# Graph attention on one core: queries as three bf16 parts a node, spread to edges through ranges of 42 nodes

**Profile.** How to read it: one execution, slowest core, us unless ns; L and a number is a source line. 1 busy time by engine, 2 the same in 40 slices (tenths; PEclk the granted TensorE clock), 3 DMA queues, 4 the chain that set the end, 5 groups by cost and what they waited for, 6 DMA issues and landing times.

```text
span 2111.5 us, 35080 instructions
## 1 busy us (share of the span) xinstructions
PE 1514.5 (72%) x10434; PEld 1363.0 (65%) x10434; DVE 1726.1 (82%) x2897; ACT 803.2 (38%) x1889; POOL 1491.4 (71%) x1580
## 2 busy tenths in 40 slices
PE   6677777777767777777668677677777777777764
PEld 5576666666666666666667566666666666766752
DVE  6687777787777887888888888898888888998996
ACT  1123322333333333333333343344444444544446
POOL 0377777777777777777777777777777777777750
PEclk9899999999999999999998999998999999999985
DMA  8877777777666666666666666766777777767741
GB/s 284 304 215 231 223 218 232 218 222 229 197 212 205 188 215 203 197 215 201 200 215 197 208 214 196 223 209 198 224 217 230 218 222 234 225 218 237 217 143 51
DMA packets 231807, 449.01 MB, mean 213 GB/s; under 512 B 42082, under 2 KB 151752, under 8 KB 218974
## 3 DMA queue, kind: packets, MB, share of 16 engines
q1 hardware_dynamic: 156304, 241.36, 34.7%
q0 software_dynamic: 75312, 205.36, 33.0%
HBM read 404.57 MB, written 41.99 MB: 211 GB/s over the span
## 4 chain that ended last, share of the span: by engine, by line
POOL 39%; issue 25%; DVE 21%; DMA 10%; PE 2%; ACT 2%; DVEq 0%; SPq 0%; POOLq 0%; ACTq 0%
POOL kv L784 38%; DMA kv<-kv_tab,src_all 9%; DVE kve L1494 5%; DVE hot_en L1552 4%; DVE prod L1505 2%; DVE logit L1514 2%; POOL kv_spare L784 1%; DVE logit L1592 1%; DMA xt_buf<-xT 1%; DVE wv L1542 1%; PE q_all L908 1%; DVE logit L1612 1%; ACT wt_ps L1168 1%; DVE kve L1489 1%; DVE tab_buf L1385 1%
## 5 line engine op out<-in xcount | busy, mean ns | idle before, releaser
L784 POOL DMA_INDIRECT kv<-kv_tab,src_all x1498 | 1420.6, 948 | 480.2 <-issue 432.5
L1494 DVE TENSOR_TENSOR kve<-kv,e_ps 128x768 f32<-128x768 f32 (+1 forms) x392 | 419.0, 1083 | 202.4 <-DMA kv<-kv_tab,src_all 202.2
L908 PE MATMUL q_all<-q_win,hot_ne 128*128 128x128 f32 x3136 | 454.2, 306 | 49.9 <-DVE prod L1505 49.2
L908 PEld LDWEIGHTS q_all<-q_win,hot_ne 128*128 128x128 f32 x3136 | 428.4, 219 | 74.0 <-issue 73.8
L1020 PE MATMUL sum_ps<-wv,hot_en 128*128 128x136 f32 x3136 | 412.8, 283 | 72.8 <-ACT logit L1188 38.9
L1168 ACT ACTIVATE wt_ps<-logit,used_b 128x64 f32<-128x64 f32 x196 | 62.3, 318 | 1054.4 <-DVE logit L1514 535.5
L1020 PEld LDWEIGHTS sum_ps<-wv,hot_en 128*128 128x128 f32 x3136 | 382.2, 191 | 86.9 <-ACT logit L1188 46.1
L893 PE MATMUL e_ps<-we,ea 128*128 128x128 f32 x1568 | 249.5, 311 | 175.0 <-DVE kve L1494 167.0
L893 PE MATMUL e_ps<-we,tab_buf 128*128 128x128 f32 x1568 | 241.4, 304 | 149.2 <-DVE kve L1494 148.1
L893 PEld LDWEIGHTS e_ps<-we,ea 128*128 128x128 f32 x1568 | 216.0, 214 | 203.8 <-DVE kve L1494 131.3
L893 PEld LDWEIGHTS e_ps<-we,tab_buf 128*128 128x128 f32 x1568 | 209.4, 208 | 177.2 <-DVE kve L1494 104.5
(11 more groups left out here) (151 smaller groups left out, 1009.3 us busy)
## 6 DMA issues: line engine op xcount, KB each, us to landing
ea<-eaT SPq DMA_DIRECT2D x49, 1024.0 KB
row_b<-rel_row SPq DMA_DIRECT2D x98, 512.0 KB
tab_buf<-eaT SPq DMA_DIRECT2D x49, 1024.0 KB
kv<-kv_tab,src_all POOLq DMA_INDIRECT x1498
q_win<-q_tab SPq DMA_DIRECT2D x252, 64.0 KB
sum_tab<-sums SPq DMA_DIRECT2D x251, 59.5 KB
kv_tab<-tab_buf SPq DMA_DIRECT2D x33, 384.0 KB, 3.9
logit<-sum_tab SPq DMA_DIRECT2D x49, 136.0 KB
```

The costliest lines, as they stand in the source:

```text
L784: pool.indirect_dma_start(out=head_rows(q) if u == t == 0 else kv[:, s, t, :], out_offset=None, in_=kv_tab[:, :], in_offset=bass.IndirectO ...
L908: mm = pe.matmul(q_ps[u][:, t * P:(t + 1) * P], hot_ne[:, 2 * par + u, t * P:(t + 1) * P], q_win[:, 2 * par + min(u, parts(q) - 1), :], st ...
L1494: dve.tensor_tensor(kve[:, s, a:TILES_G, :, :], kv[:, s, a:TILES_G, :].rearrange("p t (a c) -> p t a c", a=2), e4[:, a:TILES_G, :, :].to_b ...
```

**Starting point.**

- time, median of 3: 2112.72 us (2109.76 to 2113.82)
- the profiled execution: 2113.38 us, span 2111.5 us
- PE / PEld busy: 1514.5 / 1363.0 us (72% / 65%)
- DVE busy: 1726.1 us (82%)
- ACT busy: 803.2 us (38%)
- POOL busy: 1491.4 us (71%)
- granted clock of PE, mean: 0.924
- DMA, mean: 213 GB/s

**Reference program.**

```python
q = (x @ Wq + bq);  k = (x @ Wk + bk);  v = (x @ Wv + bv)   # (N, 8, 16)
e = edge_attr @ We                                           # (E, 8, 16)
alpha = einsum('ehd,ehd->eh', q[dst], k[src] + e) / sqrt(16)
attn  = segment_softmax(alpha, dst)
out   = segment_sum(attn[:, :, None] * (v[src] + e), dst)
# then, per node: gate between out and x @ Wskip + bskip, layer norm, relu, residual, layer norm
```

**Patch.** Each f32 query is stored as three bf16 values: its rounding, the rounding of what is left, and the rest. A node is thus three rows of 128 bf16 values in `q_tab`. A range of 42 nodes fills 126 rows of the contraction; each range serves 256 edges, so a pair has four ranges and loads each with its own transfer from a node number of its own. The one-hot has the three rows of a node set, and is bf16. ACT and DVE take turns to split the queries, for the first 1,536 nodes in the table stage and for the others within the loop. Two reductions over `dst` now go by 256 edges, and the flag also asks that no range is wider than 42 nodes. PE's waits for the node units are each made once per value instead of in every step.

```diff
-        q_tab = nc.dram_tensor("q_tab", (ROWS, C), F32).ap()
+        q_tab = nc.dram_tensor("q_tab", (ROWS, QC), BF16).ap()      # QC = 3 * C
+        q_parts = q_tab.rearrange("n (k c) -> (n k) c", c=C)
-        q_win = sb("q_win", [P, 4, C])
-        hot_ne = sb("hot_ne", [P, 4, EDGES_G])
+        q_win = sb("q_win", [P, 2 * QUARTERS, C], BF16)
+        hot_ne = sb("hot_ne", [P, 4, EDGES_G], BF16)
+        q_made = sb("q_made", [P, 4, 2, Q_PARTS, C], BF16)
...
@@ SP, table stage @@
             for r in range(TAB_ROUNDS):
                 table_store(r)
-                if r < Q_ROUNDS:
-                    sp.dma_start(ahead_rows[:, r:r + 1, :], q_ahead[...]).then_inc(ahead_st, 16)
+                if r == 11:
+                    sp.wait_ge(qleft_ok, 3)
+                    for k in range(Q_ROUNDS):
+                        sp.dma_start(ahead_rows[:, k:k + 1, :], ahead3[...]).then_inc(ahead_st, 16)
@@ SP, loop @@
             def load_queries(q):
+                firsts_of = [sp.value_load(dst_all[0:1, q * TILES_Q + 2 * k:q * TILES_Q + 2 * k + 1], ...)
+                             for k in range(QUARTERS)]
...
-                for u in range(parts(q)):
-                    sp.dma_start(q_win[:, 2 * (q % 2) + u, :], q_tab[bass.ds(nodes[2 * q + u], P), :]
+                for k in range(QUARTERS):
+                    sp.dma_start(q_win[0:Q_ROWS, QUARTERS * (q % 2) + k, :], q_parts[bass.ds(firsts_of[k] * Q_PARTS, Q_ROWS), :]
                                  ).then_inc(qw_ld[q % 2], 16)
@@ PE @@
                 for t in range(TILES_G):
-                    mm = pe.matmul(q_ps[u][:, t * P:(t + 1) * P], hot_ne[:, 2 * par + u, t * P:(t + 1) * P],
-                                   q_win[:, 2 * par + min(u, parts(q) - 1), :], start=True, stop=True)
+                    mm = pe.matmul(q_ps[u][:, t * P:(t + 1) * P], hot_ne[0:Q_ROWS, 2 * par + u, t * P:(t + 1) * P],
+                                   q_win[0:Q_ROWS, QUARTERS * par + 2 * u + t // 2, :], start=True, stop=True)
...
             def queries_and_skips(q):
-                if seen["xr"]:
+                if seen["xr"] > met["xr"]:
                     pe.wait_ge(xr_ev, seen["xr"])
+                    met["xr"] = seen["xr"]
@@ ACT @@
                 act.activation(dist_ne[:, :], row_b[...], ACT.Abs,
-                               bias=neg_id[:, :]).then_inc(disten_ok, 1)
+                               bias=neg_id[:, :], scale=float(Q_PARTS)).then_inc(disten_ok, 1)
...
+            def query_high(r):
+                k = r - Q_AHEAD
+                act.wait_ge(qrow_ev, k + 1)
+                if k >= 4:
+                    act.wait_ge(qrow_st[r % 4], 16 * len(range(r - 4, Q_AHEAD - 1, -4)))
+                n = q_blocks(r)
+                act.copy(q_made[:, r % 4, 0:n, 0, :], q_full[:, r % 2, 0:n, :]).then_inc(qcast_ok, 1)
+            def query_middle(r):
+                act.wait_ge(qleft_ok, 2 * (r - Q_AHEAD) + 4)
+                n = q_blocks(r)
+                act.copy(q_made[:, r % 4, 0:n, 1, :], q_full[:, r % 2, 0:n, :]).then_inc(qcast_ok, 1)
@@ DVE, table stage @@
-            for r in range(7):
+            for r in range(6):
                 table_rows(r)
+            dve.wait_ge(qcast_ok, 1)
+            dve.tensor_tensor(q_ahead[:, :, :, :], q_ahead[:, :, :, :], ahead3[:, :, :, 0, :], ALU.subtract
+                              ).then_inc(qleft_ok, 1)
...
             for r in range(7, 10):
                 table_rows(r)
+            dve.wait_ge(qcast_ok, 2)
+            dve.tensor_tensor(ahead3[:, :, :, 2, :], q_ahead[:, :, :, :], ahead3[:, :, :, 1, :], ALU.subtract
+                              ).then_inc(qleft_ok, 1)
@@ DVE, loop @@
+            def query_rest(r):
+                dve.wait_ge(qcast_ok, 2 * (r - Q_AHEAD) + 3)
+                n = q_blocks(r)
+                dve.tensor_tensor(q_full[:, r % 2, 0:n, :], q_full[:, r % 2, 0:n, :], q_made[:, r % 4, 0:n, 0, :],
+                                  ALU.subtract).then_inc(qleft_ok, 1)
+            def query_low(r):
+                dve.wait_ge(qcast_ok, 2 * (r - Q_AHEAD) + 4)
+                n = q_blocks(r)
+                dve.tensor_tensor(q_made[:, r % 4, 0:n, 2, :], q_full[:, r % 2, 0:n, :], q_made[:, r % 4, 0:n, 1, :],
+                                  ALU.subtract).then_inc(qleft_ok, 1)
@@ DVE, the flag @@
-            dve.tensor_tensor(over[:, :], highs[:, :], group_next, ALU.subtract).then_inc(gap_ok, 1)
+            dve.tensor_tensor(over[:, 0, :], highs[:, :], quarter_next, ALU.subtract).then_inc(gap_ok, 1)
+            dve.scalar_tensor_tensor(over[:, 1, :], highs[:, :], float(1 - Q_NODES), quarter_base, ALU.add, ALU.subtract
+                                     ).then_inc(gap_ok, 1)
```

More of the change, by code:

```diff
@@ L52 @@
 HALF = PAIRS // 2
-EDGE_ROWS = 9
+EDGE_ROWS = 13
+QUARTERS = 4
+QUARTER = 256
+Q_NODES = 42
+Q_ROWS = 126
 BLOCK = 4
@@ L76 @@
 BIAS_K = 3
+Q_PARTS = 3
+QC = Q_PARTS * C
 STAGES = ("xr", "seen", "gate", "keep", "mix", "inv1", "off1", "unit", "turn", "bend", "lift", "back", "rows", "spread", "inv2",
@@ L229, in build @@
         edge_f = sb("edge_f", [FP, EDGE_ROWS, FK])
-        highs = sb("highs", [HALF, 4])
-        over = sb("over", [HALF, 4])
+        highs = sb("highs", [HALF, 8])
+        over = sb("over", [HALF, 2, 8])
         gaps = sb("gaps", [FP, 2, FK])
@@ L250, in build @@
         g_q = kv[:, 0, 1, 0:C]
+        g_q3 = kv[:, 0, 2, 0:QC // 2].bitcast(BF16)
         g_ea = ea[:, 0, 0:P]
@@ L254, in build @@
         g_dst_f = prod[:, 1, P:2 * P]
-        g_same = hot_ne[:, 0, 0:P]
-        g_apart = hot_ne[:, 0, P:2 * P]
-        g_before = hot_ne[:, 0, 2 * P:3 * P]
+        g_same = hot_en[:, 0, 0, :]
+        g_apart = hot_en[:, 0, 1, :]
+        g_before = hot_en[:, 0, 2, :]
         g_own = kve[:, 0, :, :, :].rearrange("p t a c -> p (t a) c")
@@ L274, in build @@
         dst_rows_f = logit[0:HALF, 2 * PAIR:4 * PAIR]
-        group_base = edge_f[0:HALF, 5:7, :].rearrange("p a k -> p (a k)")
-        group_next = edge_f[0:HALF, 7:9, :].rearrange("p a k -> p (a k)")
+        quarter_base = edge_f[0:HALF, 5:9, :].rearrange("p a k -> p (a k)")
+        quarter_next = edge_f[0:HALF, 9:13, :].rearrange("p a k -> p (a k)")
         carve = [0]
@@ L317, in build @@
         xq = xt_buf[:, :, :].rearrange("p s n -> p (s n)")[:, 0:4 * UW].rearrange("p (s n) -> p s n", s=4)
-        q_made = tab_buf[:, :, :, :].rearrange("p s b c -> p (s b c)")[:, 0:4 * UW].rearrange(
-            "p (s b c) -> p s b c", s=4, c=C)
+        tab_flat = tab_buf[:, :, :, :].rearrange("p s b c -> p (s b c)")
+        q_full = tab_flat[:, 0:2 * UW].rearrange("p (s b c) -> p s b c", s=2, c=C)
+        ahead3 = kve[:, :, :, :, :].rearrange("p s t a c -> p (s t a c)")[:, 0:Q_ROUNDS * TB * QC // 2].bitcast(
+            BF16).rearrange("p (r b a c) -> p r b a c", r=Q_ROUNDS, b=TB, c=C)
         spot_x = kv[0:FP, 1, :, :].rearrange("p t c -> p (t c)")[:, 0:FK * C].rearrange("p (k c) -> p k c", k=FK)
@@ L401, in build @@
         fix_ok = sem("fix_ok")
-        fix_st = sem("fix_st")
         sums_st = sem("sums_st")
@@ L440, in build @@
         qrow_ev = sem("qrow_ev")
+        qcast_ok = sem("qcast_ok")
+        qleft_ok = sem("qleft_ok")
         qrow_st = [sem(f"qrow_st{s}") for s in range(4)]
@@ L495, in windows_loaded @@
         def windows_loaded(q):
-            return 16 * sum(parts(p) for p in range(q % 2, q + 1, 2))
+            return 16 * QUARTERS * (q // 2 + 1)
         def evicted(q, u):
@@ L562, in _ @@
                 table_store(r)
-                if r < Q_ROUNDS:
-                    sp.dma_start(ahead_rows[:, r:r + 1, :], q_ahead[:, r, :, :].rearrange("p b c -> p (b c)").unsqueeze(1)
-                                 ).then_inc(ahead_st, 16)
+                if r == 11:
+                    sp.wait_ge(qleft_ok, 3)
+                    for k in range(Q_ROUNDS):
+                        sp.dma_start(ahead_rows[:, k:k + 1, :],
+                                     ahead3[:, k, :, :, :].rearrange("p b a c -> p (b a c)").unsqueeze(1)
+                                     ).then_inc(ahead_st, 16)
                 if r + TSLOTS < TAB_ROUNDS:
@@ L579, in store_queries @@
             def store_queries(r):
-                sp.wait_ge(qrow_ev, r - Q_AHEAD + 1)
-                sp.dma_start(q_rows(r), q_made[:, r % 4, 0:q_blocks(r), :]).then_inc(qrow_st[r % 4], 16)
+                sp.wait_ge(qleft_ok, 2 * (r - Q_AHEAD) + 5)
+                n = q_blocks(r)
+                sp.dma_start(q_rows(r), q_made[:, r % 4, 0:n, :, :].rearrange("p b a c -> p b (a c)")
+                             ).then_inc(qrow_st[r % 4], 16)
             def queries_landed(r):
@@ L690, in _ @@
                         store_first(q - 4)
+                    if q - 4 in build:
+                        store_queries(build[q - 4])
                     if q == PAIRS + 4:
@@ L829, in tile_rows @@
                     pool.sem_inc(g_go, 1)
```

(87 more changed lines are left out.)

13 lines of the change are left out of this document (6 added, 7 removed).

**Forecast.** The prediction took POOL's gathers, one every 1.25 us, to bound the loop. It summed 2112.7 + 3.7 (table-stage subtractions) + 1 (transfers) - 1.5 (absorbed) - 0.5 (drain) to about 2115.5 us, range 2110 to 2123 us.

**After the run.** About level: a run takes 0.34% more time than it did.

The changed kernel takes 2118.8 us (median of 12 runs, 2115.14 to 2122.62), the kernel before in the same comparison 2112.15 us (12 runs, 2109.05 to 2113.96). The ratio is 1.0034, 95% interval 1.0025 to 1.0043: 6.7 us slower by the medians. The profiled execution of the changed kernel took 2115.71 us, one of its faster runs, so its trace holds only a part of the difference.

A forecast was written before the change was run, and what follows sets the result against it.

The forecast's parts named there:

- within 0.2%: Whole kernel: outcome class given chance 0.52, beside 0.11 for faster and 0.37 for slower by over 0.2%.
- The sum: Whole kernel: 2112.7 + 3.7 + 1 (transfers) - 1.5 (absorbed) - 0.5 (drain), about 2115.5 us.
- the change leaves the gathers as they are: Loop: POOL's gathers, 1.253 us each over 1,562 steps, set the span and stay unchanged.
- the two small subtractions fall into DVE's room: Loop: two small DVE subtractions for each of 44 query rounds fit beside a pair's 10.02 us.
- two DVE subtractions of 1,536 elements: Table stage, on the path before the gathers begin: 1.84 us each, 3.7 us together added.
- 1.5 us absorbed: Table stage: DVE's idle moments take some of the added work, 1.5 us off the sum.
- 1 us for transfers: Table stage: stores of the first queries grow by half, estimated at 1 us added.
- PE's time is off the path: Loop: most of the query spread's 454.2 us should go in bf16, but POOL doesn't wait for PE.
- The 0 to 2 us that the drain was to give back: Drain after the last gather: PE's part gives back 0 to 2 us, 0.5 in the sum.
- the many small query loads: Loop: four smaller loads a pair fit SP's room; rival: 256-byte rows delay stores or gathers, 2130 us or more, no chance given.
- DVE's own time in the loop is free: Loop: DVE has room beside a pair's 10.02 us, so its added work there costs nothing.

**Why the prediction was right in its figure and only half right in its reasons.**

The prediction said 2115.5 us, 2110 to 2123; it was 2118.8 us, slower as forecast, though "within 0.2%" had been given the largest chance and the time is 0.34% longer. The sum had 2.8 us to add, and 6.7 us were measured.

The change costs time in two places, and the prediction had priced only one of them. The main cause, by both measurements the larger (4.0 and 5.1 us against 3.2 and 4.2) though not by more than their uncertainty, is in the loop, where POOL's gathers set the pace: single gathers became longer. Each of the 44 query rounds in the loop brings two DVE subtractions of 128x256 with both inputs in SBUF, and a gather that starts under one waits until it is over. With one-input instructions of the same length in their place the kernel took 2114.81 us, 1.0015 of the kernel before instead of 1.0034: 4.0 us by the ratios, uncertain by about 2.7 us (an estimate from their intervals). The trace agrees: 26 gathers that started under the subtractions were 145 ns longer on average, 3.8 us in all, and 26 under the one-input instructions weren't longer at all. Put into every pair of the kernel before, such subtractions cost 12.5 us more than one-input instructions as long as they: 97 gathers that started under them were 138 ns longer on average, while 112 under the one-input ones were not longer at all. The Trainium skill, "SBUF — State Buffer", section "Who interferes with whom", states that a VectorE instruction with two SBUF inputs contends with a GpSimd instruction that reads SBUF, and that one with a single SBUF input outside the two-port modes doesn't. The runs agree with both halves, if the gather counts as such a reader: it takes its row numbers from SBUF, though no run shows that this read is what is held up. The same section tells of a probe in which `tensor_tensor` didn't stall a DMA. The indirect gather here was held up by as much as 0.64 us, and the measurement decides.

The step that failed is the sentence that the change leaves the gathers as they are, and with it that the two small subtractions fall into DVE's room; the sum had no term for them. It was read from the diff: POOL's code is the same. But the trace before already had 21 stretched gathers, 2.5 us in all. Apart from the first gather of all (0.35 us of it), each lay under a small DVE instruction of the node units with both inputs in SBUF, and none lay under the large ones, which have an input in PSUM or read only one. This was the sign to look for, as here in the kernel before:

```profile
702.18 0.42 DVE L1622 SCALAR_TENSOR_TENSOR logit<-logit 128x256 f32<-128x256 f32 x1
702.28 1.14 POOL L784 DMA_INDIRECT kv<-kv_tab,src_all  x1 [0.30 <-issue]
```

The other 3.2 us were forecast in the right stage and by the wrong mechanism. The prediction charged the table stage 3.7 us for two DVE subtractions of 1,536 elements, less 1.5 us absorbed, and 1 us for transfers, 3.2 us together. That this equals what was measured is luck. The subtractions took 1.75 us each, close to the 1.84 us of the sum, but the step that was seen to grow was SP's: the four stores of the first queries, issued together, held the next table load back by 3.67 us. With only these stores moved behind the loop the kernel took 2115.63 us, ratio 1.0019, 3.2 us less by the ratios. With both edits it took 2109.57 us, 0.9995 (0.9985 to 1.0005) of the kernel before, with the table stage's two subtractions still in it. So the two causes together account for the whole loss, 7.2 us by the ratio 1.0034, and how it is shared between them is known to a few us only. One thing stays open: the moved stores leave the thirteenth table store even earlier than the kernel before had it (a step of 1.7 us against 2.8), so a cost of the order of 1 us of the two subtractions may hide behind that. The kernel without them can't tell: its table stage began 4.5 us late because of POOL's writing of the zeros.

Right was that PE's time is off the path. The spread fell from 454.2 to 139.6 us and nothing came back; with the bf16 spread alone the kernel took 2111.35 us, ratio 1.0002. The 0 to 2 us that the drain was to give back (0.5 in the sum) didn't show: from the last gather to the end the bf16 spread alone had 71.6 us, the kernel before 71.5. In the changed kernel this stretch was even longer, 73.5 us, and 72.1 to 74.9 us in the profiles of its five variants. What lengthens it isn't shown; it isn't the faster spread or the lower clock, which the kernel with 71.6 us has too. In line with the forecast is that the many small query loads cost nothing that can be measured: with one load a pair in place of four, on top of the one-input instructions, the ratio was 1.0017 against 1.0015, and the kernel with both edits has all the loads and is as fast as the kernel before.

Right for this change, but not in general, was that DVE's own time in the loop is free. Two one-input instructions in every pair of the kernel before, 0.73 us together, cost 5.5 us by the ratio, though the gathers kept their pace, because DVE was then behind when they ended: the stretch after the last gather grew from 71.5 to 79.3 us. The change itself adds its instructions between 120 and 576 us of the span only, and with both edits made DVE's added time in the loop was still there, at no cost that can be measured.

**What to carry to other kernels.**

Where POOL's gathers set the pace, look at what DVE runs when each one starts: give the DVE instructions beside them an input in PSUM or only one input where that can be done, and judge a new one by its operands, not by its length alone. Compare the step from start to start against its median and see under which instructions the long steps lie; a busy share shows nothing of it. And when stores are collected into one burst on the queue that also issues the loads of a pipeline, the issue time of the burst (here four at 0.67 to 1.08 us) is a hole in that pipeline.

**What the runs showed of the hardware that was not expected.**

- Gathers that start under a DVE instruction with two SBUF inputs take up to 1.59 us instead of 0.95, waiting through two such instructions in a row. How many are held depends on where each happens to start: in the changed kernel's profile 26 gathers started under the 88 instructions.
- With 315 us less work in the spread, PE's granted clock fell from 0.924 to 0.801 as a mean over its two levels, 1.2 and 2.4 GHz, and the f32 matmuls of the node sums, which the change doesn't touch, went from 283 to 355 ns. They alone gave back 168 of the 315 us. Less work on an engine made its other work slower, here at no cost.
- The table stage varies from one execution to the next: in four profiles of kernels that share it unchanged the gathers start between 78.2 and 82.4 us. So costs of 0.2%, as here, can't be read from single profiles.
